# The projection f of a graph attention kernel, computed as three float32r products per chunk instead of one float32 product

**Trace summary.** How to read it: one execution, slowest core, us unless ns; L and a number is a source line. 1 busy time by engine, 2 the same in 40 slices (tenths; PEclk the granted TensorE clock), 3 DMA queues, 4 the chain that set the end, 5 groups by cost and what they waited for, 6 DMA issues and landing times.

```text
span 159.9 us, 2681 instructions; the slowest of 8 cores (157.9 to 159.9 us)
## 1 busy us (share of the span) xinstructions
PE 148.7 (93%) x1011; PEld 100.4 (63%) x1011; DVE 132.2 (83%) x225; ACT 105.1 (66%) x125; POOL 67.9 (42%) x47
## 2 busy tenths in 40 slices
PE   0699999999999999999999999999999999999960
PEld 0345555555555555579999998899855555564430
DVE  0378676798999998889969999999999999972872
ACT  3000535886999999999949688989599594121041
POOL 1000499741455677777750533399100005700121
PEclk9999999999999999999999999999999999999997
DMA  4999999999997863432640788322021000000014
GB/s 108 263 299 330 327 332 318 340 312 352 314 316 241 256 199 92 124 107 57 209 131 4 200 200 265 126 66 88 0 66 70 0 0 0 0 4 0 0 66 148
DMA packets 8075, 25.30 MB, mean 158 GB/s; under 512 B 896, under 2 KB 1024, under 8 KB 7936
## 3 DMA queue, kind: packets, MB, share of 16 engines
q1 hardware_dynamic: 8016, 25.11, 50.5%
q10 hardware_dynamic: 48, 0.03, 0.1%
HBM read 24.29 MB, written 0.85 MB: 157 GB/s over the span
## 4 chain that ended last, share of the span: by engine, by line
PE 81%; DVE 10%; issue 3%; DMA 3%; POOLq 0%; POOL 0%
PE ps L960 11%; PE ps L956 11%; PE ps L957 11%; PE ps L993 9%; PE ps L912 9%; PE ps L995 9%; PE ps L994 9%; PE ps L930 7%; PE ps L1072 5%; DMA S<-fq 3%; DVE S L724 2%; DVE S L718 2%; DVE ps L691 1%; DVE ps L669 1%; DVE ps L736 1%
## 5 line engine op out<-in xcount | busy, mean ns | idle before, releaser
L993 PE MATMUL ps<-S,V 128*128 128x208 f16 (+1 forms) x152 | 43.3, 285 | 0.4 <-DVE S L724 0.4
L994 PE MATMUL ps<-S,V 128*128 128x208 f16 (+1 forms) x152 | 43.2, 284 | 0.0
L995 PE MATMUL ps<-S,V 128*128 128x208 f16 (+1 forms) x152 | 43.2, 284 | 0.0
L956 PE MATMUL ps<-qs,xs 128*128 128x416 f16 (+1 forms) x136 | 40.6, 298 | 0.0
L960 PE MATMUL ps<-qs,xs 128*128 128x416 f16 (+1 forms) x136 | 40.6, 298 | 0.0
L957 PE MATMUL ps<-qs,xs 128*128 128x416 f16 (+1 forms) x136 | 40.6, 298 | 0.0
L365 POOL TENSOR_TENSOR xs<-V,xs 128x1024 f16<-128x1024 f32 x13 | 27.7, 2135 | 17.3 <-ACT xs L406 17.3
L370 POOL TENSOR_TENSOR V<-v,V 128x1024 f16<-128x1024 f32 x8 | 17.3, 2167 | 16.8 <-ACT V L424 16.8
L912 PE MATMUL ps<-S 128*128 128x416 f32 x32 | 14.2, 610 | 5.3 <-DMA S<-fq 5.3
L403 ACT ACTIVATE V<-V,sc 128x1024 f32<-128x1024 f32 x13 | 14.8, 1140 | 6.0 <-DVE sc L564 6.0
L993 PEld LDWEIGHTS ps<-S,V 128*128 128x128 f16 x152 | 14.9, 98 | 5.8 <-DVE S L724 1.5
(11 more groups left out here) (94 smaller groups left out, 236.0 us busy)
## 6 DMA issues: line engine op xcount, KB each, us to landing
v<-x_nat SPq DMA_DIRECT2D x13, 512.0 KB, 5.2
adj_t<-adjT SPq DMA_DIRECT2D x13, 416.0 KB, 7.4
V<-xT SPq DMA_DIRECT2D x7, 512.0 KB, 13.8
V<-xT SPq DMA_DIRECT2D x3, 1024.0 KB, 20.2
S<-fq SPq DMA_DIRECT2D x4, 465.0 KB, 7.3
S<-WgT SPq DMA_DIRECT2D x4, 256.0 KB, 10.3
W_n<-W SPq DMA_DIRECT2D x1, 1024.0 KB, 21.2
xs<-x_rows SPq DMA_DIRECT2D x3, 256.0 KB, 3.2
```

Source lines behind the costliest of these rows:

```text
L956: nc.tensor.matmul(dst[:, j, :], x_hi, q_high, start=(k == 0), stop=False)
L993: nc.tensor.matmul(dst, x_hi, w_hi, start=(t == 0 and lo == 0), stop=False)
L994: nc.tensor.matmul(dst, x_hi, w_lo, start=False, stop=False)
L995: last = nc.tensor.matmul(dst, x_lo, w_hi, start=False, stop=(t == T - 1))
```

**Old kernel.**

| | us |
|---|---|
| median of 3 runs | 162.05 |
| lowest and highest | 161.82, 162.14 |
| the profiled execution, its own time | 161.9 |
| its span on the slowest core (157.9 to 159.9 over the cores) | 159.9 |
| TensorE (PE) busy | 148.7 (93%) |
| VectorE (DVE) busy | 132.2 (83%) |
| ScalarE (ACT) busy | 105.1 (66%) |
| GpSimd (POOL) busy | 67.9 (42%) |
| mean granted TensorE clock, by core | 0.990 to 1.000 |

**Task.**

```python
f = x @ Wf + bf
g = x @ Wg + bg
e = relu(f @ g.T)
attention = softmax(where(adj > 0, e, -9e15), axis=1)
out = layernorm(x + attention @ (x @ W + bW))
```

**Modification.** For every chunk of f, ScalarE now copies x and Wf together into a float32r tile (928 columns), which rounds them. VectorE subtracts that from the x part and GpSimd subtracts it from the Wf part, each into float32r. TensorE makes three float32r products per chunk and output tile (high by high, high by rest, rest by high), 48 in place of 16 float32 ones. They have the same 416 columns and the same sums in PSUM. Besides, TensorE runs eight float32 products of 128 x 128 x 128 on a tile of two alternating numbers at its start, and two after the first chunk's high products; nothing reads their result. The tile `dense` is written by two memsets of VectorE ahead of its `ones`.

```diff
+        with nc.sbuf_tensor("fq_r", [P, 2, KC, NQ + D], F32R) as rounded:
+            fq_r = rounded
...
+        xq_r, Wf_r = fq_r[:, :, :, 0:NQ], fq_r[:, :, :, NQ:NQ + D]
+        fq_hi32 = fq_r[:, 0, :, :].bitcast(F32)
...
+            for k in range(KC):                                   # gpsimd
+                pool.wait_ge(fq_hi, k + 1)
+                nc.gpsimd.tensor_tensor(Wf_r[:, 1, k, :], Wf_s[:, k, :], fq_hi32[:, k, NQ:NQ + D],
+                                        ALU.subtract).then_inc(Wf_lo, 1)
...
+            for k in range(KC):                                   # scalar
+                act.wait_ge(f_in[k], 16)
+                nc.scalar.copy(fq_r[:, 0, k, :], fq_s[:, k, 0:NQ + D]).then_inc(fq_hi, 1)
             for m in range(KC):
-                act.wait_ge(f_in[m], 16)
                 act.wait_ge(f_done, m + 1)
...
+            for i, value in enumerate(DENSE):                     # vector
+                nc.vector.memset(dense[:, :, i], value).then_inc(dense_ready, 1)
...
                 amax(stat(XQ_STAT + k), xq_s[:, k, :])
                 amax(stat(WF_STAT + k), Wf_s[:, k, :])
+                dve.wait_ge(fq_hi, k + 1)
+                nc.vector.tensor_tensor(xq_r[:, 1, k, :], xq_s[:, k, :], fq_hi32[:, k, 0:NQ],
+                                        ALU.subtract).then_inc(xq_lo, 1)
...
+            rows = dense[:, :, :].rearrange("p a b -> p (a b)")   # tensor
+            pe.wait_ge(dense_ready, len(DENSE))
+            def warm_up(n):
+                for _ in range(n):
+                    nc.tensor.matmul(ps[:, Q_BANK, 0:P], rows, rows, start=True, stop=True)
+            warm_up(WARM_UP)                                      # 8
             for k in range(KC):
-                pe.wait_ge(f_in[k], 16)
+                pe.wait_ge(fq_hi, k + 1)
                 for m in range(KC):
-                    last = nc.tensor.matmul(ps[:, F_BANK + m, 0:NQ], Wf_s[:, k, m * P:(m + 1) * P], xq_s[:, k, :],
-                                            start=(k == 0), stop=(k == KC - 1))
+                    nc.tensor.matmul(ps[:, F_BANK + m, 0:NQ], Wf_r[:, 0, k, m * P:(m + 1) * P], xq_r[:, 0, k, :],
+                                     start=(k == 0), stop=False)
+                if k == 0:
+                    warm_up(FILL)                                 # 2
+                pe.wait_ge(xq_lo, k + 1)
+                pe.wait_ge(Wf_lo, k + 1)
+                for m in range(KC):
+                    dst, columns = ps[:, F_BANK + m, 0:NQ], slice(m * P, (m + 1) * P)
+                    nc.tensor.matmul(dst, Wf_r[:, 0, k, columns], xq_r[:, 1, k, :], start=False, stop=False)
+                    last = nc.tensor.matmul(dst, Wf_r[:, 1, k, columns], xq_r[:, 0, k, :], start=False,
+                                            stop=(k == KC - 1))
                     if k == KC - 1:
                         last.then_inc(f_done, 1)
```

More of the change, by code:

```diff
@@ L20 @@
 F32 = mybir.dt.float32
+F32R = mybir.dt.float32r
 F16 = mybir.dt.float16
@@ L66, in gnn_kernel @@
     TAIL_TILES = 4
+    WARM_UP, FILL = 8, 2
+    DENSE = (0.73105858, -1.37795275)
     HALVES = ((0, HQ), (HQ, NQ))
@@ L110, in gnn_kernel @@
         ones = sb("ones", [P, P], F32)
+        dense = sb("dense", [P, P // 2, 2], F32)
         S_flat = S[:, :, :].rearrange("p t n -> p (t n)")
@@ L170, in gnn_kernel @@
         v_in = [sem(f"v_in{n}") for n in range(V_RING)]
-        ident_zeroed, ident_ready, ones_ready, half_ready = (sem("ident_zeroed"), sem("ident_ready"),
-                                                             sem("ones_ready"), sem("half_ready"))
+        ident_zeroed, ident_ready, ones_ready, half_ready, dense_ready = (sem("ident_zeroed"), sem("ident_ready"),
+                                                             sem("ones_ready"), sem("half_ready"), sem("dense_ready"))
         fbg_parts = sem("fbg_parts")
+        fq_hi, xq_lo, Wf_lo = sem("fq_hi"), sem("xq_lo"), sem("Wf_lo")
         nbg_ready, fbg_ready, f_done, f_ready = sem("nbg_ready"), sem("fbg_ready"), sem("f_done"), sem("f_ready")
```

**Forecast.** TensorE was taken to bound the kernel: f ends 2.7 us earlier, the first score tile moves about 1.6 us, less some tenths where VectorE paces, so 162.05 - 1.5 = 160.5 us, range 159.3 to 162.0.

**Effect.** The kernel now needs 0.59% less time.

| | us | ratio to before | 95% interval |
|---|---|---|---|
| before | 162.09 | | |
| changed | 160.85 (160.57 to 161.17) | 0.9941 | 0.9919 to 0.9963 |

The kernel became faster by 0.6%, which is 0.95 us (0.60 to 1.31, the ratio's interval times 162.09). The ratio is made from fast runs alone, without one of 187.25 us of the kernel before, and it is not the quotient of the two medians, which lie 1.24 us apart. The profiled execution has a span of 158.8 us on its slowest core in place of 159.9.

A forecast was written before the change was run, and what follows sets the result against it.

The forecast's parts named there:

- TensorE bounds the kernel, so a shorter f moves everything behind it: From f through q to the scores: TensorE has 81% of the chain of waits, so the shift should stay.
- some tenths: In the part after the first score tile that VectorE paces: some tenths of the shift are lost.
- About 3 us of f's time before were a slow start: f before: 32 passes take 14.16 us, though at the later 0.35 us each they would take 11.2.
- A float32r pass costs 0.18 to 0.20 us: f's new products: at 0.18 to 0.20 us per pass, 48 passes take 9 to 10 us.
- The strongest way to a slower kernel: f: float32r passes cost 0.35 us, f ends at 23.2, kernel about 166 us; chance of slower by over 0.2%: 0.13.
- The warm-up is over before the data come, and f ends near 16.6 us, a gain of 2.7: Start and end of f: first high part at 6.4 us after the warm-up, f ends near 16.6 in place of 19.3.
- VectorE's scale chain stays near 24.6 us: Before the scores: the chain rests on landings of x, so ScalarE splits x pair 1 from about 25.5 us, not 26.71.
- ScalarE is free for q's high parts at 27.8 us, and they follow at 0.66 us each: Between q and scores: ScalarE free at 27.8 in place of 29.31 us; four high parts and rests at 0.66 each.
- The first score tile moves by about 1.6 us: Start of the scores: the first tile needs all four high parts and rests, so it moves by about 1.6 us.

**Why the prediction came out right, with a smaller gain than forecast.**

The forecast was 160.5 us, a gain of 1.5 us; measured were 160.85 us and a gain of 0.95 (0.60 to 1.31). Direction and range held; the size was overstated. In part the number is luck: the forecast had 2.7 us gained in f and 1.1 us of it lost before the scores, and measured were 1.62 and 0.44, so one error took back part of the other.

The main cause of the measured gain is the end of TensorE's slow start. The stage of f, from the landing of its first chunk to the first product of q, went from 13.51 to 11.89 us (means over eight cores). The eight dummy products alone, with f's float32 products as they were, bring it to 11.83 us and the kernel to a ratio of 0.9881, twice the gain of the change. The float32r products alone bring the stage to 12.73 us and the kernel to 0.9949, but on top of the dummy products they gain nothing. At full rate the two forms of f cost the same: 32 float32 passes at 0.35 us are 11.2 us, and 48 float32r passes at 0.187 us (9.0 us), with 1.0 us from the landing to the first of them and 0.6 us for the two fill products, are 10.6 before any wait for the rests. On the three cores of the changed kernel with no stretch at half rate f takes 11.2 to 11.6 us.

- **TensorE bounds the kernel, so a shorter f moves everything behind it.** Right. From the row that follows the first score tile to the last operation of VectorE it is 124.55 us in both kernels. The forecast of "some tenths" lost on the way there was too careful.
- **About 3 us of f's time before were a slow start.** Right for the slowest core: the passes of core 5 were 0.70 us apart until 10.9 us and 0.35 after, and with the dummy products alone its 32 passes take 11.44 us in place of 14.16. Over the cores it was less, 13.51 - 11.2 = 2.3 us. What the prediction didn't compare is its own 11.3 us for the new f (5.31 to 16.6) with these 11.2: by its own numbers the float32r products had nothing to add.
- **A float32r pass costs 0.18 to 0.20 us.** Right: 0.187. The strongest way to a slower kernel, 0.35 us for all of them, did not happen, though part of it did (next point).
- **The warm-up is over before the data come, and f ends near 16.6 us, a gain of 2.7.** This is the term that was mis-sized. Its own parts, 6.4 us and 9 to 10 us of passes, give 15.4 to 16.4, and nothing says what the rest is. f ended at 17.25 us on core 5, a gain of 2.06 there, of which 0.31 is an earlier landing, and 1.62 in the mean of stage lengths. Of the 1.1 us that are missing, 0.5 is that the slowest core had the longer f before (14.02 us against the mean of 13.51), and 0.6 that f's stage took 11.89 us and not 11.3. The dummy products end at 4.84 us, and ScalarE needs 0.96 us to round a chunk that lands at 4.98; TensorE had a gap of 1.16 us, and then its passes were 0.34 us apart until about 9.4 us. Five cores have this, with a stage of 12.0 to 12.3 us. With twelve dummy products in place of eight no core has it, f's stage is 11.52 us and the ratio 0.9900. The prediction counted the rounding as a delay of the data and not as an idle gap of TensorE. The gap alone does not explain it, though: in a kernel with the same eight dummy products and the same f, where GpSimd's additions came later, five cores came out of gaps of 1.3 to 2.1 us at full rate. What decides on a core stays open.
- **VectorE's scale chain stays near 24.6 us.** Wrong by 0.9 us on core 5, where it gave the last scale of q at 25.5. VectorE's operation on 128x4 numbers now starts beside GpSimd's addition of 1.95 us and takes 1.57 us in place of 0.19. Six cores of eight have an operation of 0.8 to 1.6 us there, and they alone lose 0.56 to 0.60 us before the end of the first score tile; the mean over the cores went from 13.94 to 14.38 us. With the addition held back behind that operation it is 13.98, so 0.4 us of the gain is lost there. The hold-up by itself does not cost this. Two cores of the kernel before had it, with 1.6 and 1.9 us, and five with the dummy products alone, and none of them lost anything. What differs is when the addition ends: 6.2 us after q's start there, 7.1 in the changed kernel. The float32r products finish the four output tiles of f 0.37 us apart, the float32 ones 0.70, so ScalarE and GpSimd start on the tiles 0.9 us closer to q, with a chain of 5.2 us and the addition behind them. This order of events is read from the rows; no run changed the order of the products.
- **ScalarE is free for q's high parts at 27.8 us, and they follow at 0.66 us each.** They began at 28.55 us, since the split of x pair 1 began at 26.41 and not at 25.5. But four of them took 2.10 us, 0.53 each: the 0.66 was TensorE's pace and not ScalarE's. That is how the first score tile could move by 1.50 us on core 5 with the high parts only 0.76 us earlier.
- **The first score tile moves by about 1.6 us.** On the slowest core it moved by 1.50 (33.25 to 31.75), but 0.31 us of this is that the first chunk landed earlier in that execution (4.98 against 5.29). Counted from the landing, the mean over the cores moved by 1.19. The forecast took one core for the chip.
- **Nothing changes at the end.** Not said, but assumed. From VectorE's last operation to the end of the span it is 2.44 us in place of 2.11. All four kernels with float32r products have 2.40 or more there, and the one with dummy products alone has 2.11. What causes it stays open.

The difference of the mean spans closes: -1.62 (f) + 0.44 (before the scores) + 0.33 (end) + 0.06 (landing) = -0.79 us, against -0.8 between the mean spans of 158.8 and 158.0.

On the collision the Trainium skill bears, "SBUF — State Buffer", section "SBUF: two separate sides": VectorE in a two-port mode and GpSimd take one port pair as an exclusive lock, held for the whole instruction, so that the loser waits. The trace agrees in the waiting: 0.19 us alone, 1.57 us beside the addition, and it ends within 0.03 us of it. In which mode VectorE ran the operation no row shows; its 128x1 operations behind it took 0.21 us beside the next addition, at 24.66 and 24.91 us. On the slow start the Trainium skill, "TensorE: Matmul & The Clock Gate", section "What's actually happening", says that TensorE runs at 1.2 GHz until it has been busy for a while and at 2.4 GHz after. The spacing of the passes agrees: float32 passes of 416 columns are 0.70 us apart at first in the kernel before and 0.35 later, and float32r passes 0.34 and then 0.19. The granted clock of the profile does not show it; it reads 1.00 in both stretches.

**What to carry to other kernels.**

Where a change pairs a cheaper computation with a warm-up, time the warm-up alone first: here it was worth 1.9 us, and the whole change 0.95. Also compare the two forms at full rate: 32 passes at 0.35 us are 11.2 us, and 48 at 0.187 with their rounding took 11.2 to 11.6. Dummy products that last until the data can be used, rounding included, were the safer choice: with twelve no core fell to half rate, and in the changed kernel, with eight, five of eight did. When a change moves a stage on the critical path or the order in which its outputs finish, list what its consumers on GpSimd will now run beside, and when that ends: a small VectorE operation can be held up for as long as a large GpSimd one runs, and whether it costs anything depends on how late it comes out.

**What the runs showed of the hardware.**

- A float32r product of 128 x 128 x 416 is one pass where a float32 one is two of 0.35 us, and its passes start 0.187 us apart. That is the length of its weight load (0.188 us); a float16 pass of the same columns has a weight load of 0.098 us and a spacing of 0.176. The float32r load seems to set the spacing, which no run tested by itself.
- The granted clock does not show the slow start. In the kernel before, core 5 has 1.00 from 5.3 to 10.9 us, where the passes are 0.70 us apart, and from 11.3 to 19.0 us, where they are 0.35 apart. The table by stretches of the changed kernel's core 5 (stretch, length, then busy us and count of PE, PEld, DVE, ACT and POOL, the granted clock, DMA share, GB/s) has 1.00 both where four passes take 1.75 us (from 6.00) and where they are 0.19 us apart:

```profile
5.00:8.00 3.00, 2.00 (x7) 1.94 (x8) 3.00 (x4) 1.91 (x2) 1.97 (x2) 1.00 0.94 253
...
12.00:17.25 5.25, 5.25 (x30) 5.20 (x28) 3.91 (x8) 0.95 (x2) 0.84 (x2) 1.00 0.94 304
```

- VectorE's subtraction of 416 columns took 1.68 us beside GpSimd's two subtractions in the first chunk (6.08 us) and 0.58 us in the second, where it ran while GpSimd stood idle.
